# When the dequantisation pieces begin, and how the first normalisation is laid out, in a two-layer recurrent block

### What is the reference?

```
xn = layernorm(x)
s  = state_space(xn)                    # 64 heads of 64, 8 groups, state 128, causal conv of 4 taps
g  = silu(ffn(xn; dq(w1), dq(w2), dq(w3)))   # dq: blocks of 64 weights -> nearest of 16 code values * absmax
x  = x + s * g
xn = layernorm(x)
s  = attention(xn)                      # 16 x 16 per token
g  = silu(top2_of_16_experts(xn))
x  = x + s * g
```

```
gate, hbc, dt = split(xn @ in_proj.T);   x, B, C = split(silu(conv(hbc)))
dt = softplus(dt + dt_bias);             state = state * exp(dt * A) + (dt * x) B
y  = state C + x * D;                    out = (rmsnorm_by_group(y) * norm_weight * silu(gate)) @ out_proj.T
```

### Which lines change?

In `ssm_phase` a piece begins at places 3 and 7 instead of 0 and 4: `q_end`, `q_scale`, `q_start` move from c = 0 to c = 3 on VectorE; the first piece begins in the prologue and the last one ends at place 7. On VectorE `x_and_m` of the next slot stands ahead of the product that writes `yn`, and `low_output` of place 1 stands behind the state update. On ScalarE the first two masks of a slot stand ahead of `high_part`, on GpSimd the first two adds ahead of `rs`. `norm_phase` loses its loops: 16 tiles are written out, a tile's statistics are computed right behind the normalisation of the tile before, its projection is added up two tiles later. In `step_phase` two pairs of VectorE operations become one operation each. `wx` outlives `ssm_phase`: the tail's first `xn` is loaded into it at place 4 of the last iteration, instead of at the start of the tail (each such load is now two DMAs of one half).

```diff
 # norm_phase, VectorE (the other engines: the same steps in a plain Python loop)
-            def step(n, i, k):
-                dve.bn_stats(stat[:, r, :], x[:, k % 4, :]).then_inc(stats, 1)
-                plain_wait(dve, loaded[0], 16, stats, n + 1)
-                dve.bn_aggr(mv[:, r, :], stat[:, r, :]).then_inc(mean_var, 1)
-                if k > 0:
-                    low_part(n, k)
-                dve.wait_ge(rstd_ok, n + 1)
-                dve.tensor_scalar(xn[:, r, :], ...).then_inc(normed, 1)
-                if k > 1:
-                    out_part(n - 1, k - 1)
+            row_stats(0)
+            for n in range(NT):
+                normalise(n)
+                if n + 1 < NT:
+                    row_stats(n + 1)
+                if n == 0:
+                    split_weights()
+                if n > 0:
+                    low_part(n - 1)
+                if n > 1:
+                    out_part(n - 2)
 # norm_phase, ScalarE
-            with act.Fori(0, NT // 2) as i:
-                for r in range(2):
-                    act.wait_ge(turned, 2 * i + r + 1)
-                    act.wait_ge(stored[r], 16 * i + 1)
+            for n in range(NT):
+                r = n % 2
+                act.wait_ge(turned, n + 1)
+                if n > 1:
+                    act.wait_ge(stored[r], 16 * (n // 2))
                 act.activation(xh[:, r, 0, :], tp[r][:], ACT.Copy).then_inc(hi_ok, 1)
 # step_phase, VectorE
-            dve.tensor_scalar(t1[:], z, -1.0, None, ALU.mult).then_inc(v, 1)
-            dve.wait_ge(v, 1)
-            dve.tensor_tensor(t1[:], t1[:], z, ALU.min).then_inc(v, 1)
+            dve.scalar_tensor_tensor(out=t1[:], in0=z, scalar=-1.0, in1=z, op0=ALU.mult, op1=ALU.min).then_inc(v, 1)
...
 # ssm_phase
+        def q_piece(it, s):
+            return 2 * it + (s + 1) // 4
+        def q_parts(s, kind, place):
+            return () if kind == "last" and s == SLOTS - 1 else q_plan[(s + 1) % 4][place]
 # sync engine
+                if kind == "last" and s == 4:
+                    sp.wait_ge(in_done, XBC * (GQ * it + 2) + 1)
+                    for n in range(SEQ // P):
+                        for a in range(2):
+                            sp.dma_start(wx[:, a, 0:KD, n * P:(n + 1) * P].bitcast(F32),
+                                         xnt_dram[n, :, a].rearrange("p (k t) -> p k t", k=KD)).then_inc(ahead.tail_xn_ld, 16)
 # GpSimd
                 for i in split_at(s, kind):
                     low_piece(it, i)
+                q_adds(q_piece(it, s), q_parts(s, kind, 0))
                 plain_wait(pool, half_ok, 1, sq_done, u + 2)
...
-                q_adds(it, s, 0)
                 if has_next(s, kind):
                     x_parts(...)
-                q_adds(it, s, 1)
+                q_adds(q_piece(it, s), q_parts(s, kind, 1))
 # VectorE, prologue
                 scan(1, 0, 1, 0)
+                q_scale(0, 0)
+                q_start(0, 0)
                 x_and_m(0, 0, 0, 0)
 # VectorE, slot
-                if s == 1:
-                    low_output(it, (2, 3))
...
                     dve.tensor_tensor(state[:], state[:], p_ou[:], ALU.add).then_inc(s_done, 1)
+                if s == 1:
+                    low_output(it, (2, 3))
                 if kind != "first":
                     low_part(u - 1)
-                if c == 0:
-                    if kind != "first":
-                        q_end(2 * it + s // 4 - 1)
-                    q_scale(it, s)
+                if c == 3:
+                    q_end(q_piece(it, s) - 1)
+                    if has_next(s, kind):
+                        q_scale(it, s)
                 scan(u + 2, ...)
+                if c == 3 and has_next(s, kind):
+                    q_start(it, s)
                 ...  # conv of mid
-                if c == 0:
-                    q_start(it, s)
+                if has_next(s, kind):
+                    x_and_m(u + 1, ...)
                 dve.wait_ge(rs_done, u + 2)
                 dve.wait_ge(sg_done, u + 2)
                 dve.scalar_tensor_tensor(out=yn[:, r, :], in0=p_yi[:], ...).then_inc(yn_done, 1)
-                if has_next(s, kind):
-                    x_and_m(u + 1, ...)
...
             def drain(v):
-                q_end(QPIECES - 1)
                 low_part(v)
 # ScalarE, slot (masks(place, which) calls q_masks of the piece that q_piece gives)
+                masks(0, 0)
                 for i in split_at(s, kind):
...
+                masks(0, 1)
                 if kind != "first":
                     high_part(u - 1)
...
                 extra(mid[:1])
-                q_masks(it, s, 0, 0)
-                q_masks(it, s, 0, 1)
                 extra(mid[1:])
```

More of the change, by code:

```diff
@@ L102, in norm_phase @@
         ident = sb("ident", [P, P])
[L103 to L113, removed]
+        tp = [ctx.enter_context(nc.psum_tensor(f"n0_tp{i}", [P, DM], F32)) for i in range(2)]
+        wraw = sb("wraw", [P, KD, HEADS])
+        wsp = sb("wsp", [P, KD, 2, HEADS], F32R)
+        bias = sb("bias", [P, HEADS])
+        part = sb("part", [P, 2, HEADS])
+        pd = [ctx.enter_context(nc.psum_tensor(f"n0_pd{i}", [P, 512], F32)) for i in range(2)]
         loaded = [sem(f"loaded{i}") for i in range(4)]
@@ L120, in norm_phase @@
         block = ctx.enter_context(nc.Block())
[L122 to L131, removed]
         @block.sync
         def _(sp):
-            sp.dma_start(x[:, 0, :], src_dram[0:P, :]).then_inc(loaded[0], 16)
-            sp.dma_start(ident[:], S.ident_dram).then_inc(id_ld, 16)
[L137 to L150, removed]
-            def step(n, i, k):
-                if k > 0:
[L154 to L160, removed]
@@ new lines, in load, with store @@
+            def load(n):
+                sp.dma_start(x[:, n % 4, :], src_dram[n * P:(n + 1) * P, :]).then_inc(loaded[n % 4], 16)
+            def store(n):
+                sp.wait_ge(lo_ok, n + 1)
+                sp.dma_start(xnt_dram[n], xh[:, n % 2, :, :].bitcast(F32)).then_inc(stored[n % 2], 16)
+            load(0)
+            sp.dma_start(ident[:], S.ident_dram).then_inc(id_ld, 16)
+            for n in range(1, 4):
+                load(n)
+            sp.dma_start(wraw[:], w_dram).then_inc(const_ld, 16)
@@ L161, in _ @@
+            sp.dma_start(bias[:], b_dram.partition_broadcast(P)).then_inc(const_ld, 16)
+            for n in range(NT):
+                if n + 4 < NT:
+                    sp.wait_ge(normed, n + 1)
+                    load(n + 4)
+                if n > 0:
+                    store(n - 1)
+            store(NT - 1)
             for r in range(2):
-                sp.wait_ge(stored[r], 16 * NT // 2 + 1)
+                sp.wait_ge(stored[r], 16 * NT // 2)
         @block.gpsimd
         def _(pool):
-            pool.memset(half[:], -0.5).then_inc(var_eps, 1)
@@ L167, in _ @@
-            pool.wait_ge(var_eps, 1)
-            with pool.Fori(0, NT // 2) as i:
-                for r in range(2):
[L171 to L174, removed]
+            pool.memset(half[:], -0.5).then_inc(half_ok, 1)
@@ L176, in _, with row_stats @@
+            pool.wait_ge(half_ok, 1)
+            for n in range(NT):
+                r = n % 2
+                pool.wait_ge(mean_var, n + 1)
+                pool.tensor_scalar(ve[:, r, :], mv[:, r, 1:2], EPS, 1.0, ALU.add, ALU.mult).then_inc(var_eps, 1)
+                pool.wait_ge(var_eps, n + 1)
+                pool.tensor_tensor(rstd[:, r, :], ve[:, r, :], half[:], ALU.pow).then_inc(rstd_ok, 1)
         @block.vector
         def _(dve):
-            def step(n, i, k):
-                r = k % 2
-                dve.wait_ge(loaded[k % 4], 16 * (i + k // 4) + 16)
-                dve.bn_stats(stat[:, r, :], x[:, k % 4, :]).then_inc(stats, 1)
-                plain_wait(dve, loaded[0], 16, stats, n + 1)
-                dve.bn_aggr(mv[:, r, :], stat[:, r, :]).then_inc(mean_var, 1)
-                if k > 0:
-                    low_part(n, k)
+            def row_stats(n):
+                dve.wait_ge(loaded[n % 4], 16 * (n // 4) + 16)
+                dve.bn_stats(stat[:, n % 2, :], x[:, n % 4, :]).then_inc(stats, 1)
+                dve.wait_ge(stats, n + 1)
+                dve.bn_aggr(mv[:, n % 2, :], stat[:, n % 2, :]).then_inc(mean_var, 1)
@@ L220, in last, with split_weights, low_part @@
[L220 to L225, removed]
+            def split_weights():
+                dve.wait_ge(const_ld, 32)
+                dve.tensor_copy(wsp[:, :, 0, :], wraw[:]).then_inc(wsplit, 1)
+                dve.wait_ge(wsplit, 1)
+                dve.tensor_tensor(wsp[:, :, 1, :], wraw[:], wsp[:, :, 0, :].bitcast(F32), ALU.subtract).then_inc(wsplit, 1)
+            def low_part(n):
+                r = n % 2
+                dve.wait_ge(turned, n + 1)
+                dve.wait_ge(hi_ok, n + 1)
+                dve.tensor_tensor(xh[:, r, 1, :], tp[r][:], xh[:, r, 0, :].bitcast(F32), ALU.subtract).then_inc(lo_ok, 1)
@@ new lines, in out_part @@
+            def out_part(n):
```

(133 more changed lines are left out.)

80 lines of the change are left out of this document (27 added, 53 removed).

### What does the profiler show before the change?

The page is one execution under the profiler, slowest core; times in us unless marked ns, Lnnn a source line. Parts: engine busy times, 40 slices in busy tenths (PEclk is TensorE's granted clock), DMA queues, the critical chain, the costliest instruction groups (busy, mean ns, idle before and its releaser), DMA issues. The chain is left out here.

```text
span 2706.3 us, 42209 instructions
## 1 busy us (share of the span) xinstructions
PE 2537.4 (94%) x12392; PEld 2034.3 (75%) x12392; DVE 2010.6 (74%) x2638; ACT 1421.4 (53%) x2380; POOL 1551.3 (57%) x1279
## 2 busy tenths in 40 slices
PE   6599999999999999999999999999959999989997
PEld 5477777777777777777777777777747888777775
DVE  5589888889989888898988989888833344444433
ACT  2366666666666666666676666666632222222111
POOL 1267878787787878778787777878630000240000
PEclk9999999999999999999999999999979999999999
DMA  5622322222222144222222232222124321333201
GB/s 190 189 84 73 98 67 77 78 75 96 69 83 77 67 127 124 94 81 72 80 80 76 73 97 68 80 76 76 65 80 131 125 64 67 126 100 100 74 32 55
DMA packets 164769, 239.81 MB, mean 89 GB/s; under 512 B 26944, under 2 KB 87488, under 8 KB 164560
## 3 DMA queue, kind: packets, MB, share of 16 engines
q1 hardware_dynamic: 162976, 233.22, 27.2%
q0 software_dynamic: 1712, 5.56, 0.7%
HBM read 196.92 MB, written 41.81 MB: 88 GB/s over the span
## 5 line engine op out<-in xcount | busy, mean ns | idle before, releaser
L693 POOL TENSOR_TENSOR m_q_acc<-m_q_acc,m_q_mask 128x576 f32<-128x576 f32 x448 | 660.5, 1474 | 102.4 <-ACT m_q_mask L952 67.2
L60 PE MATMUL m_p_in<-m_xn,m_wx 128*128 128x512 f32 x2304 | 564.8, 396 | 10.6 <-issue 9.4
L60 PEld LDWEIGHTS m_p_in<-m_xn,m_wx 128*128 128x128 f32 x2304 | 431.6, 190 | 104.3 <-issue 10.2
L745 DVE SCALAR_TENSOR_TENSOR m_cv<-m_p_in,m_cp,m_cv 128x511 f32<-128x511 f32 (+2 forms) x576 | 426.7, 745 | 94.0 <-ACT m_cv L914 80.4
L60 PE MATMUL m_p_ou<-m_ow,m_yt 128*128 128x512 f32 x1536 | 396.8, 408 | 6.8 <-DVE m_yt L776 6.8
L60 PE MATMUL m_p_gate<-m_wg,m_xn 128*128 128x512 f32 x1536 | 378.0, 395 | 0.7 <-ACT m_sg L926 0.7
L947 ACT ACTIVATE m_q_mask<-m_q_w 128x576 f32<-128x576 f32 x448 | 303.6, 678 | 131.9 <-DVE m_q_w L804 98.7
L60 PEld LDWEIGHTS m_p_ou<-m_ow,m_yt 128*128 128x128 f32 x1536 | 285.6, 193 | 67.2 <-issue 7.3
L60 PEld LDWEIGHTS m_p_gate<-m_wg,m_xn 128*128 128x128 f32 x1536 | 283.7, 188 | 59.8 <-ACT m_sg L926 1.1
L1113 PEld LDWEIGHTS m_p_yi<-m_dtx,m_dec 128*128 128x128 f32 x2048 | 248.6, 193 | 101.6 <-issue 55.5
L952 ACT ACTIVATE m_q_mask<-m_q_mask 128x576 f32<-128x576 f32 x448 | 307.4, 686 | 14.2
(11 more groups left out here) (193 smaller groups left out, 3820.4 us busy)
## 6 DMA issues: line engine op xcount, KB each, us to landing
m_dab<-dat SPq DMA_DIRECT2D x128, 512.0 KB, 3.7
m_raw<-in_wx_dram SPq DMA_DIRECT2D x90, 256.0 KB, 2.6
m_raw<-in_ow_dram SPq DMA_DIRECT2D x64, 256.5 KB, 3.9
t_xn<-xnt SPq DMA_DIRECT2D x32, 512.0 KB, 6.4
m_raw<-in_wg_dram SPq DMA_DIRECT2D x62, 256.0 KB, 3.0
m_q_w<-in_w_dram SPq DMA_DIRECT2D x32, 288.0 KB, 3.7
dq<-m_q_res SPq DMA_DIRECT2D x32, 288.0 KB, 2.3
xnt<-n_xh SPq DMA_DIRECT2D x16, 512.0 KB, 2.9
```

The source lines that it names most:

```text
L60: last = pe.matmul(out, stat(a, k), mov(b, k), start=(n == 0), stop=(n == 3 * kt - 1))
L693: pool.tensor_tensor(q_acc[:], q_acc[:], q_mask[:, j % 2, :, :], ALU.subtract).then_inc(q_add, 1)
L745: dve.scalar_tensor_tensor(out=cv[:, b, j, d:SEQ], in0=p_in[j % 2][:, 0:SEQ - d], scalar=cp[:, b, j, 3 - d:4 - d], in1=cv[:, b, j, d:SEQ], ...
```

### How long did it take before?

| what | value |
| --- | --- |
| time, median of 3 | 2713.31 us (2711.65 to 2717.1) |
| the profiled execution's own time; its span | 2708.13 us; 2706.3 us |
| busy over the span: TensorE, VectorE, ScalarE, GpSimd | 2537.4, 2010.6, 1421.4, 1551.3 us |
| busy from 300 to 1700 us (1400 us): the same | 1355.38, 1253.29, 922.93, 1111.39 us |
| TensorE's granted clock from 300 to 1700 us | 0.99 |
| last VectorE instruction of the first normalisation begins | 67.77 us |
| first projection of `ssm_phase` begins | 101.00 us |
| last output product of `ssm_phase` begins | 2000.78 us |
| first feed-forward product begins | 2021.28 us |

### What happened to the run time?

Faster: a run takes 1.6% less time than it did.

The changed kernel takes 2668.69 us (median; 2662.73 to 2674.41) against 2713.47 us of the kernel before beside it: a ratio of 0.9838 with a 95% interval of 0.9817 to 0.986. It is 44.8 us faster, inside the forecast range, but 63 us had been forecast. The profiled execution of the changed kernel took 2666.06 us, and its span is 2664.2 us.

A forecast was written before the change was run, and what follows sets the result against it. TensorE was taken to bound the long phase, busy 1355 of 1400 us. Terms of 42 + 12 + 0.7 + 8.4 = 63 us gave a forecast of 2650 us, 8 times in 10 between 2628 and 2685.

The forecast's parts named there:

- the step phase, which had been given 0.7: Step phase: one fused operation on its chain would win 0.7 us.
- the seam: Seam to the tail: the load of `xn` no longer holds TensorE, 5.4 us won.
- the 42 us of the long phase: Long phase: 42 us of TensorE's 68.6 us of waits, for the mask product and under "issue", counted as won.
- the 5 us of a piece: VectorE, long phase: closing and beginning a piece costs about 5 us, which should mostly fit into slack at place 3.
- 26.6 us of the old waits: Long phase: the rest of 68.6 us, given back to GpSimd's later `rs`, ScalarE's masks ahead of `high_part`, and `yn`.
- 12 us from doing without the loops and their table loads: First normalisation: without loops and with statistics ahead, 12 of TensorE's 24.6 us of waiting won.
- The last piece was given 3 us: Seam to the tail: the last piece no longer delays the drain, about 3 us won.
- The way to slower: Slot heads: masks wait for GpSimd's adds, delaying `high_part` and transposes; 96 times 1 us, 2745 us; slower overall 0.06.

### Why was the prediction right in direction and too high?

The kernel went from 2713.5 to 2668.7 us. By the two profiled spans, 42.1 us apart, it is won in three places: the start, where the first projection of the long phase comes 18.6 us sooner (18.0 by the first normalisation, 0.6 by the step phase, which had been given 0.7); the last slots of the long phase and the seam to the tail, 9.3 and 7.5 us; and the steady slots of the long phase, 14.6 us. What a longer prologue takes back is 9.5 us. The forecast of 63 us failed at one term, the 42 us of the long phase, of which some 11 came. That the time still lies in the forecast range is in part luck: the normalisation and the seam gave 6.0 and 2.1 us more than their terms, by mechanisms that the forecast had, and the profiled tail, whose work the change left alone, was 1.6 us shorter.

**The step that failed: that the 5 us of a piece "should mostly fit" into VectorE's slack at place 3.** The slack had been read at place 3, but a piece begins at places 3 and 7, and a place-7 slot has one projection of TensorE less (12 matmuls of 2.9 us) to hide behind: 11.3 us long before the change, against 14.2 us at place 3. VectorE runs through place 7 without a gap, its four piece operations cost 4.2 us of it, and the next slot's first product waits 1.5 to 1.7 us until VectorE has made `yn`, the last thing that it needs from there: 23.9 us in 15 waits between 200 and 1900 us, where before the mask product had been waited for behind places 0 and 4. The forecast had counted `yn`, with GpSimd's `rs` and ScalarE's masks, among what gives 26.6 us of the old waits back; it put no price on place 7. The waits also lower the clock: 11 of all 17 on `yn` have a stretch at the 1.2 GHz level beside them, 44.4 us in all. With VectorE's piece work at place 7 cut to 2 of 64 columns, and all of place 3 kept, the kernel took 2625.4 us: the 2.8 us of work left out at this one place are worth 43.3 us, some 2.7 us in each of 16 turns. The waits on `yn` make 22.3 us of it, and 17.1 us are the clock, which was at the 1.2 GHz level for 10.2 us instead of 44.4. So the main cause that keeps the change at 44.8 us is the half of the pieces that was moved to a slot with no room; the half at place 3 did fit, as forecast: from 200 to 1900 us no wait stands in front of the products of place 4 any more. Whether another place would have had room for the other half was not run.

**A cost that the forecast lacked: ScalarE's second loop fetches its code anew.** The change won 13.3 us in the first 56 steady slots and 1.3 in the next 56, with the same work in both. In the second half ScalarE stops for 2.5 to 3.3 us at the head of a loop turn, waiting for nothing that the trace names, and the queue for instructions carries 39 packets where it carried 8. With 110 increments of an unused semaphore put ahead of ScalarE's code of the long phase, and nothing else changed, the packets were 9, the second half took 802.2 instead of 816.3 us, and the kernel 2657.3 us: 11.4 us for where the code lies, by ratios to the kernel before whose intervals don't meet. The Trainium skill, "Runtime: NRT & Kernel Launch", section "Instruction fetch mechanics", says that a taken branch whose target isn't in the two pages at hand makes the engine fetch that page by DMA before it goes on; the trace agrees in kind, with pauses of 2.5 to 3.3 us beside 39 packets, though the packets are of 8 KB (0.32 MB in 39), half of the page that it gives. Which address makes the difference isn't shown; that it is the place of the code alone, is.

**The first normalisation: the mechanism was right, the size too small at its phase and too large in the sum.** Forecast were 12 us from doing without the loops and their table loads; the phase ended 18.0 us sooner. Written out on ScalarE alone, it ended at 57.2 us, against 68.1 with all loops and 49.8 with everything written out and reordered: 10.9 us belong to ScalarE's loop and the seven table loads that fell away with it, 7.4 to the other loops and the order. The Trainium skill, "ScalarE: Activation LUTs", section "What ACT_TABLE_LOAD costs", gives 1283 ns for one load; the trace has 1283 ns. Seven of them are 9.0 of the 10.9 us, which fits loads that stand whole on the way from a tile's transposes to its low half; the other 1.9 us are not explained. But with the loops of the normalisation put back the kernel took 2672.7 us, only 4.0 more, and the second half of the long phase 802.2 instead of 816.3 us: the written-out code is what moved ScalarE's later loop, and so 14.1 of its 18.3 us came back.

**The prologue: not in the forecast.** The first piece now begins there, and in front of the first products stand its scaling and first comparison. The wait for the mask product is 8.4 us there; with that product put ahead of the piece it was 2.6 us, and the products of slot 8 came 7.8 us sooner behind the first projection. That was one execution, whose span was no shorter, so what it is worth in the kernel's time is not shown. Beside a memset of GpSimd the comparison took 3.11 us, against 1.18 us in a steady slot; that the memset slows it was not tested.

**The end: larger than the forecast, by another share.** The load of `xn` no longer holds TensorE (5.4 us before), the load of `dq` still does (7.0 us before, 6.7 after); the seam is 7.5 us shorter. The last piece was given 3 us: in the code it no longer stands ahead of the last output product, and that product's wait for its operand shrank by 3.5 us. Before and after (timelines of TensorE, idle time in brackets):

```profile
2000.78 4.42 PE L60 MATMUL m_p_ou<-m_ow,m_yt 128*128 128x512 f32 x12 [5.15 <-DVE m_yt L776]
1967.76 3.05 PE L60 MATMUL m_p_ou<-m_ow,m_yt 128*128 128x512 f32 x12 [1.68 <-DVE m_yt L761]
```

The slots from the second half to that product came out 9.3 us shorter; the other 5.8 us hold the ordinary gain of these slots, and no run parts them further.

**The way to slower didn't open.** The masks ahead of the high half, and the adds ahead of `rs`, were feared for 96 us and also named, with `yn`, as what gives more than a third of the old waits back. With ScalarE's code moved, putting both back in their old places took 2665.6 against 2657.3 us, by the ratios to the kernel before 0.9814 against 0.9792 with intervals that overlap a little: no gain, so the new places don't hold back the rest. In the slot where TensorE waits, `rs` is ready 7 us before `yn` begins.

### What carries over to other kernels?

Slack is read at every place that work is moved to, here at place 7 as well as at place 3: in a slot with one projection less, 2.8 us of moved work cost 2.7 us per turn. A short idle gap of a busy TensorE can cost again behind it: here 34.8 us of waits went with 44.4 us at half the clock, 22 us more; before the change 51.6 us of waits went with 27.3 us at half the clock, 14 us more. So the price of a wait is taken from the stretch and not from the waits alone. After writing out one phase, compare two halves of a later rolled loop and count the packets of the instruction queues: where the code of a loop comes to lie can cost as much as the phase had won.

### What did the runs show of the hardware?

110 added instructions that do nothing made the kernel 11.4 us faster: the same ScalarE loop fetched 39 packets of instructions in 850 us, or 8 or 9, by where it lay. A loop of eight turns on ScalarE loaded its activation table in each turn, though all its turns do the same; written out, the phase had a single load.

The granted clock fell after an idle gap of only 1.7 us of TensorE, to 0.66 over the next 5 us, and one product took 2.02 instead of 1.08 us; it did so beside 11 of 17 such waits and not beside the other six. Leaving out 2.8 us a turn of VectorE's work ahead of those gaps gave 43.3 us, about twice the 22.3 us of waits that it removed, and 17.1 us of that were the clock.
